# A DLRM tower on one core: a half fill of the Gram matrix ahead of a layer, and the steps of layer 2 spread between pieces of the last fills

### Which function is being tuned?

```python
e = jnp.stack([tbl_0[ids[:, 0]], ..., tbl_25[ids[:, 25]]], axis=1)          # 512 x 26 x 128
all_emb = jnp.concatenate([r_bottom_output[:, None, :], e], axis=1)
gram = jnp.einsum('bfd,bgd->bfg', all_emb, all_emb)
z = gram[:, _TRIU_I, _TRIU_J]                                               # 351 pairs
h = jnp.concatenate([z, r_bottom_output], axis=1)
h = jnp.maximum(h @ W_top1 + b_top1, 0.0)                                   # 479 -> 512
h = jnp.maximum(h @ W_top2 + b_top2, 0.0)                                   # 512 -> 256
y = h @ W_top3
```

### What was edited?

The second half of fill 5 and batch 14 move from behind the first chunk of layer 1 of tile 1 to ahead of it. The first half of fill 5, batch 13 and batch 15 keep their neighbours otherwise. Later, the four steps of tile 1's layer 2 (k = 0 to 3) stand one by one: one before fill 7, one in its middle, one between fills 7 and 8, one behind fill 8; before, two stood before fill 7, one in its middle, none between fills 7 and 8, one behind.

```diff
             + fill(4, 0, 4) + layer_2(0, 0, 1) + fill(4, 4) + layer_2(0, 2, 3) + fill(5, 0, 4) + batches(13)
-            + layer_1(1, 0) + fill(5, 4) + batches(14) + layer_1(1, 1) + batches(15) + layer_1(1, 2)
-            + fill(6, 0, 4) + bottom(2) + fill(6, 4) + layer_2(1, 0, 1) + fill(7, 0, 3) + layer_2(1, 2) + fill(7, 3)
-            + fill(8) + layer_2(1, 3)
+            + fill(5, 4) + batches(14) + layer_1(1, 0, 1) + batches(15) + layer_1(1, 2)
+            + fill(6, 0, 4) + bottom(2) + fill(6, 4) + layer_2(1, 0) + fill(7, 0, 3) + layer_2(1, 1) + fill(7, 3)
+            + layer_2(1, 2) + fill(8) + layer_2(1, 3)
             + layer_1(2) + bottom(3) + layer_2(2) + layer_1(3) + layer_2(3))
```

### What does the profiler show before the change?

One profiled execution on the slowest core, in us unless ns is written; L12 is line 12 of the kernel. 1 busy time (PEld: TensorE's weight loads), 2 busy tenths in 40 slices (PEclk: granted clock), 3 DMA queues, 4 the chain that ended last, 5 costly groups with the idle time before them and its releaser, 6 DMA issues.

```text
span 106.7 us, 3341 instructions
## 1 busy us (share of the span) xinstructions
PE 97.6 (91%) x1472; PEld 80.8 (76%) x1472; DVE 66.5 (62%) x104; ACT 54.4 (51%) x68; POOL 60.3 (57%) x66
## 2 busy tenths in 40 slices
PE   4969999999999999999999999999967898994990
PEld 4944788888888888788778899788747895992870
DVE  0059999999999999989997423046160413733022
ACT  3115169986974967972626467238252913520020
POOL 3777777777777877778777777777770000000000
PEclk9999999999999999999999999999999999999999
DMA  1999999996896894139992284436642732190100
GB/s 24 258 364 344 379 278 310 325 374 233 268 313 256 290 355 139 42 60 255 251 302 67 55 132 128 119 91 98 132 119 74 89 83 55 27 166 24 46 0 1
DMA packets 11166, 18.48 MB, mean 173 GB/s; under 512 B 2374, under 2 KB 5366, under 8 KB 11024
## 3 DMA queue, kind: packets, MB, share of 16 engines
q1 hardware_dynamic: 8736, 13.66, 45.1%
q0 software_dynamic: 1856, 3.80, 12.1%
q10 hardware_dynamic: 560, 0.81, 2.7%
HBM read 16.49 MB, written 1.77 MB: 171 GB/s over the span
## 4 chain that ended last, share of the span: by engine, by line
PE 68%; DMA 18%; DVE 7%; ACT 3%; issue 1%; ACTq 0%; SPq 0%; DVEq 0%
PE bank L329 40%; PE bank L363 9%; DMA gram_dump<-gram_sb 8%; PE bank L394 5%; DMA ids_bc<-ids_cols 5%; DMA z<-gram_dump 5%; PE bank L341 4%; PE bank L325 3%; PE bank L409 3%; PE bank L386 3%; DVE gram_sb L518 2%; DVE one_hot L509 2%; ACT feat L448 2%; DVE lo L497 1%; ACT gram_sb L456 1%
## 5 line engine op out<-in xcount | busy, mean ns | idle before, releaser
L304 POOL DMA_INDIRECT rows_sb<-tbl,ids_sb x58 | 59.4, 1024 | 18.8 <-issue 16.5
L509 DVE TENSOR_SCALAR one_hot<-ids_bc,row_no 128x1024 fp32r<-128x1024 int32 (+1 forms) x52 | 36.5, 746 | 8.3 <-DMA ids_bc<-ids_cols 6.5
L329 PE MATMUL bank<-one_hot,hi 128*128 128x512 f32 (+1 forms) x100 | 40.1, 401 | 0.1
L329 PE MATMUL bank<-one_hot,lo 128*128 128x512 f32 (+1 forms) x100 | 38.4, 384 | 0.0
L329 PEld LDWEIGHTS bank<-one_hot,hi 128*128 128x128 f32 x100 | 18.8, 188 | 4.0 <-DVE one_hot L509 0.4
L329 PEld LDWEIGHTS bank<-one_hot,lo 128*128 128x128 f32 x100 | 18.8, 188 | 3.5 <-issue 0.2
L448 ACT ACTIVATE feat<-bank 128x512 f32<-128x512 f32 (+1 forms) x16 | 17.8, 1127 | 6.8 <-PE bank L341 6.8
L518 DVE COPY gram_sb<-bank 32x432 f32<-32x432 f32 (+2 forms) x18 | 9.9, 550 | 18.0 <-PE bank L363 17.9
L433 ACT ACTIVATE hi<-raw 128x1024 fp32r<-128x1024 f32 (+2 forms) x13 | 13.2, 1042 | 9.2 <-DMA raw<-tbl 9.0
L456 ACT ACTIVATE gram_sb<-bank 32x432 f32<-32x432 f32 (+2 forms) x18 | 8.7, 483 | 16.3 <-PE bank L363 16.2
L497 DVE TENSOR_TENSOR lo<-raw,hi 128x1024 fp32r<-128x1024 f32 (+2 forms) x13 | 15.3, 1177 | 0.3 <-ACT hi L433 0.3
(11 more groups left out here) (19 smaller groups left out, 32.0 us busy)
## 6 DMA issues: line engine op xcount, KB each, us to landing
raw<-tbl SPq DMA_DIRECT2D x12, 256.0 KB, 6.0
raw<-tbl SPq DMA_DIRECT2D x8, 320.0 KB, 5.1
ids_bc<-ids_cols SPq DMA_DIRECT2D x4, 512.0 KB, 5.3
gram_dump<-gram_sb SPq DMA_DIRECT2D x8, 216.0 KB, 4.4
raw<-tbl SPq DMA_DIRECT2D x8, 128.0 KB, 4.4
rows_sb<-tbl,ids_sb POOLq DMA_INDIRECT x58, 4.4
w1p_sb<-w_pairs SPq DMA_DIRECT2D x1, 756.0 KB
ids_bc<-ids_cols ACTq DMA_DIRECT2D x1, 512.0 KB, 5.2
```

The costliest lines, as they stand in the source:

```text
L304: pool.indirect_dma_start(out=rows_sb[:, q % ROWS_RING, k, :], out_offset=None, in_=tables[GATHERED[s]][:, :], in_offset=bass.IndirectOffs ...
L329: last = pe.matmul(oh_bank[g % 2][e][:, OH_FROM[g]:], lhsT=part[:, g % 2, col:col + D], rhs=one_hots(g, c, e), start=(c == 0 and part is h ...
L509: dve.tensor_scalar(one_hots(g, c, 0, tabs), ids_bc[:, IDS_BASE[g]:IDS_BASE[g + 1]], row_no[CHUNKS[g]][:, c:c + 1], None, ALU.is_equal).th ...
```

### How fast was the old version?

| what | value |
|---|---|
| time, median of 3 | 109.32 us (109.26 to 109.58) |
| profiled execution | 108.76 us, span 106.7 us |
| TensorE matmul busy | 97.6 us, 91% |
| VectorE, ScalarE, GpSimd busy | 66.5, 54.4, 60.3 us |
| chain that ended last | TensorE 68%, DMA 18%, VectorE 7%, ScalarE 3% |
| granted TensorE clock | 1.0 |
| DRAM traffic | 171 GB/s over the span |

### What was expected?

Bound by TensorE's order of work and the evictions behind it, then a serial tail. Fill 6 minus 1.2 (or 0.9) us, fill 7's eviction minus 0.4 to 0.5: likeliest 1.6, 109.3 to 107.7 us, range 107.2 to 108.8.

### What happened to the run time?

Slower: a run takes 1.5% more time than it did.

| kernel | median us | lowest to highest | executions |
|---|---|---|---|
| before | 109.29 | 107.72 to 110.08 | 6 |
| changed | 110.84 | 109.17 to 114.12 | 6 |

The ratio of the changed kernel to the one before is 1.0148, interval 1.0082 to 1.0213: slower by 0.8 to 2.1% on this chip, where 107.7 us was forecast. The profiled execution took 109.17 us, span 107.1 us (before: 108.76 and 106.7). Executions of one kernel spread over several microseconds here, those of the changed kernel most, and the ratios leave the disturbed ones out. The profiled execution of the changed kernel is the fastest of its six.

A forecast was written before the change was run, and what follows sets the result against it.

The forecast's parts named there:

- The path to fill 6: Start of tile 3's first fill: ScalarE's late eviction and copies leave the path, fill 6 starts 1.2 or 0.9 us sooner.
- fill 8, whose own start relative to fill 6 is unchanged: Tail: fill 8 keeps its distance from fill 6 and ends while fill 7's eviction runs.
- the 0.4 to 0.5 us that fill 7's eviction was to gain: Before fill 7's end: two steps of layer 2 instead of three, about 0.53 us each; eviction starts 0.4 to 0.5 us sooner.
- layer 1 of tile 1 sets it, starting at 80.56 as before: Ahead of fill 6: three chunks of 1.09 us and batch 15's 0.22 us end near 84.0 to 84.1, not 85.27.
- The second part: Layer 2's steps around fills 7 and 8: one fewer before fill 7's end, minus 0.4 to 0.5 us.
- The strongest way to slower: Tile 2's earlier dump hits z chunks and gathers; fill 6 gains nothing, tile 3's dump 0.5 us later: 109.8 us; slower 0.04.

The follow-up runs named there:

- each part alone: Against before (108.85 us): only fill 5's second half and batch 14 moved, 109.69 us, ratio 0.9863; only layer 2's steps spread, 108.66 us, ratio 0.9983.

### Why was the prediction wrong?

**The path to fill 6 was read rightly, but it holds in one of three traces of the changed kernel.** The prediction said that filling TensorE's 1.33 us wait for tile 1's z with half of fill 5 and batch 14 would start fill 6 about 1.2 us sooner. Counted from the start of fill 5, fill 6 started after 6.30 us in the profiled execution instead of 7.60 us, 1.3 us sooner, and ScalarE left the path. In the two other traces it started after 8.22 and 9.44 us.

**The step that failed is "fill 8, whose own start relative to fill 6 is unchanged", with the 0.4 to 0.5 us that fill 7's eviction was to gain. In the other two traces it is also "layer 1 of tile 1 sets it, starting at 80.56 as before".** Both take it that moved work costs only its busy time. Main cause: from fill 5 to fill 8 TensorE is held up by its supply of instructions. They come in blocks of 256 (packets of 16 KB on their own queue), and half a fill of tile 2 or of fill 6 is 64 products and 64 weight loads, 128 instructions in 0.67 us. At the ends of blocks TensorE stopped for want of the next one. In the profiled execution it stopped for 0.66 us in fill 6 and 1.28 us in fill 7, where the kernel before had one stop of 0.39 us, in fill 7. Fill 8 began 7.68 us after fill 6 instead of 5.87 us, and fill 7's eviction 7.18 us after it instead of 5.89 us. So 1.3 us were lost there where 0.4 to 0.5 us were to be gained, and they took back the whole gain at fill 6. A third stop, 0.58 us, stood in batch 14 ahead of layer 1, which began 3.31 us after fill 5 instead of 2.89 us; in a later trace it began 5.22 us after fill 5, behind stops of 0.90 and 1.38 us.

**What bears this out.** The stops lie 127 products apart. Counted from the kernel's start, every one of them from fill 5 to fill 8, in all ten traces whose fills are in fp32, stands at the same four places, to one product, whatever step stands there. With the wait filled and nothing else changed, one traced execution had four stops, 3.53 us in sum, and a second three, 3.15 us. With 24 instructions fewer at the start of the kernel they stood eleven or twelve products later in the program. With fills 5 to 8 at half the instructions (bf16 operands, 384 instructions fewer) and the same order, the traced execution had none and took 104.97 us. That kernel's products are also shorter, by about 1.5 us from fill 6 to fill 8, so not all of the difference is the stops'; and its other three executions took 107.2 to 108.9 us, so the fall by 3 us in the median, expected if the stops were the whole cost, is not shown.

**That the wait for z had kept the stops away is argued, not shown.** The change put 136 instructions (half a fill and batch 14) into that wait, in which nothing had been issued. Over all traces the stops from fill 5 to fill 8 sum to 1.1 to 4.5 us with the wait filled (seven traces in fp32). With layer 1 where it was they sum to 0.39 us in the kernel before, but to 2.17 us with the steps of layer 2 spread alone and to 1.86 us with 24 instructions fewer. The order of the steps shifts the sum, and an order with the wait in it has stops as well; the trace of before was a mild one.

**The second part was sized wrongly, at minus 0.4 to 0.5 us.** With the steps of layer 2 spread alone the kernel measured 0.9983 of before, 0.9929 to 1.0036. Taking half a microsecond of layer 2 from in front of fill 7's second half brings TensorE that much sooner to the end of a block, and the stop there was 0.82 us in its trace instead of 0.39 us. Work in front of such a stop hides part of it, and taking it away is little gain.

**The strongest way to slower was half right.** It had tile 2's dump, now sooner, collide with z and the gathers. It does collide, but with TensorE's instructions: with the dump held back the stop of 0.66 us in fill 6 was gone. The stop in fill 7 was then 1.98 us, and the median, 110.79 against 110.14 us, was no better.

**Whether the change is slower at all stays open.** The first comparison gave 1.0148 (1.0082 to 1.0213). In two later comparisons the same ratio was 0.9818 (0.9698 to 0.9937) and 0.9853 (0.9723 to 0.9982), while the medians of all executions were 110.14 against 109.50 us and 107.99 against 108.83 us. Over the three comparisons the changed kernel's 19 executions have a median of 110.47 us and run from 106.82 to 114.12 us, the 30 of before a median of 109.29 us and run from 107.72 to 114.58 us (in the comparison with each part alone before also reached 107.36 us). So some executions of the changed kernel reach the forecast time. The three that have a trace (109.17, 111.06 and 111.99 us) have lost it to stops of 2.5 and 4.5 us in sum, or to a late gather and one stop of 1.1 us. None of the executions near 107 us has a trace, so that they had short stops is argued, not shown. The first comparison's profiled execution, its fastest, shows why the gain did not come; why the other five took 110.45 to 114.12 us no trace shows.

### What carries over to other kernels?

Where an engine gets through 256 short instructions in some three microseconds (2.8 us of work between the last two stops here), count instructions as well as busy time. A stop on "issue" inside a run of equal products, repeated at a constant number of instructions, is the end of a block, and a wait just before it may be what hides it: filling that wait with many short instructions can give the gain back. Before moving a step ahead of another, also ask what the moved step itself waits for; batch 14 brought its gather's landing in front of layer 1. And where executions spread by several microseconds, one trace of each kernel doesn't tell the usual case.

### What did the runs show of the hardware?

- TensorE went on 1.2 to 1.5 us after the packet of the awaited block had landed (changed kernel: packets done at 80.06, 85.92 and 89.74 us, TensorE on again at 81.30, 87.22 and 91.26 us).
- The places where TensorE ran out of instructions are a fixed count of instructions from the kernel's start, and whether it stops there, and for how long, differs between executions of one kernel: at the first of the four places 0 us in one trace of the changed kernel and 0.90 us in another, at the last 1.11 to 1.56 us in three.
- An instruction packet came later when data filled the same DMA engines: it began 3.7 us after the end of its block with a tile's dump of two times 216 KB ahead of it, and 2.7 us with the dump held back (one trace each).
- A stop of 1.56 us in fill 7 was followed by a stretch of 5 us at a mean granted clock of 0.66, and a wait of 2.05 us for a gather by 4 us at 0.71. Other stops as long, of 1.55, 1.65 and 1.98 us, were followed by no fall (granted clock 1.0), nor were those of 0.58 to 1.28 us of the changed kernel's first trace.
